# Projection, paged attention and LoRA tail on one core: one value chunk goes to the end of the projection, and the first sequence is set up while it runs

**Profiler page.** How to read it: one execution, slowest core, us unless ns; L and a number is a source line. 1 busy time by engine, 2 the same in 40 slices (tenths; PEclk the granted TensorE clock), 3 DMA queues, 4 the chain that set the end, 5 groups by cost and what they waited for, 6 DMA issues and landing times. The chain is left out here.

```text
span 2391.2 us, 53986 instructions
## 1 busy us (share of the span) xinstructions
PE 2295.1 (96%) x15264; PEld 2069.8 (87%) x15264; DVE 1749.1 (73%) x3873; ACT 1646.7 (69%) x4618; POOL 832.6 (35%) x824
## 2 busy tenths in 40 slices
PE   8999999982998999999999999999996999999998
PEld 7888888872998999999999999999994777777776
DVE  4299999994998999999999999999985322222222
ACT  4488888882897999999989999899985222222221
POOL 0033333332333333333333333333314444544443
PEclk9999999995999999999999999999998999999999
DMA  5234334336998888888888888888858333333331
GB/s 192 93 115 133 115 115 132 115 114 218 312 356 277 303 297 284 293 298 299 295 289 288 297 303 297 289 289 297 299 188 253 98 100 94 102 94 100 98 93 62
DMA packets 422285, 495.31 MB, mean 207 GB/s; under 512 B 39571, under 2 KB 342723, under 8 KB 419654
## 3 DMA queue, kind: packets, MB, share of 16 engines
q1 hardware_dynamic: 376454, 347.21, 44.0%
q0 software_dynamic: 45760, 147.31, 18.7%
HBM read 290.94 MB, written 88.08 MB: 159 GB/s over the span
## 5 line engine op out<-in xcount | busy, mean ns | idle before, releaser
L882 PE MATMUL banks<-a_probsT,a_v 128*128 128x128 f32 x4096 | 542.1, 276 | 6.3 <-ACT a_probsT L739 6.3
L882 PEld LDWEIGHTS banks<-a_probsT,a_v 128*128 128x128 f32 x4096 | 498.5, 192 | 6.5 <-issue 6.5
L705 POOL DMA_INDIRECT a_v<-in_v_rows,a_vrow_now x256 | 259.6, 1014 | 598.1 <-PE banks L896 536.0
L785 DVE TENSOR_TENSOR a_kqlo<-a_kqraw,a_kqhi 128x672 fp32r<-128x672 f32 x512 | 437.0, 854 | 33.2 <-ACT a_kqhi L723 33.2
L795 DVE CUSTOM_DVE_ANT_0 a_scores<-banks,a_mask 128x544 f32<-128x544 f32 x512 | 369.0, 721 | 71.0 <-PE banks L844 53.3
L723 ACT CAST a_kqhi<-a_kqraw 128x672 fp32r<-128x672 f32 x512 | 381.3, 745 | 34.3 <-DMA a_kqraw<-in_k_cacheT 26.5
L732 ACT ACTIVATE a_probs<-a_scores,a_nmax 128x544 f32<-128x544 f32 x512 | 387.5, 757 | 5.5 <-DVE a_nmax L795 2.9
L842 PE MATMUL banks<-a_kqhi 128*128 128x272 f32 x1024 | 339.7, 332 | 51.0 <-DVE a_kqlo L785 50.9
L739 ACT COPY a_probsT<-banks 128x512 f32<-128x512 f32 x512 | 301.2, 588 | 110.8 <-PE banks L858 110.8
L858 PE MATMUL banks<-a_ident,a_probs 128*128 128x128 f32 x2048 | 307.2, 273 | 0.1
L481 PE MATMUL banks<-p_wh,p_xh 128*128 128x512 f32 x768 | 299.7, 390 | 7.6 <-DVE p_wl L338 7.6
(11 more groups left out here) (119 smaller groups left out, 4233.4 us busy)
## 6 DMA issues: line engine op xcount, KB each, us to landing
a_kqraw<-a_kcache SPq DMA_DIRECT2D x880, 128.0 KB
q_scratch<-p_xstage SPq DMA_DIRECT2D x128, 256.0 KB, 2.8
a_kqraw<-q_scratch SPq DMA_DIRECT2D x64, 512.0 KB
o_scratch<-a_oT SPq DMA_DIRECT2D x128, 256.0 KB, 5.8
f_o_raw<-o_scratch SPq DMA_DIRECT2D x128, 256.0 KB, 2.9
a_kqraw<-in_k_cacheT SPq DMA_DIRECT2D x144, 128.0 KB
p_wraw<-in_w_all SPq DMA_DIRECT2D x12, 1024.0 KB, 5.4
v_scratch<-p_vout SPq DMA_DIRECT2D x32, 256.0 KB, 2.0
```

The source lines that it names most:

```text
L705: pool.indirect_dma_start(v[:, par, j, :], None, a["v_rows"], bass.IndirectOffsetOnAxis(ap=vrow_now[:, par, j:j + 1], axis=0))\
L785: dve.tensor_tensor(kqlo[:, n % RING, :].rearrange("d (j s) -> d j s", s=PSIZE), kqraw[:, par, :, n % HK, :], kqhi[:, n % RING, :].bitcast ...
L882: last = pe.matmul(ps[:, OUT_BANK + half, P * place:P * place + P], v[:, b_par, j, D * (n % HK):D * (n % HK) + D], probsT[:, par, j, :], s ...
```

**Old kernel.**

- median of 3 runs: 2394.07 us (2393.81 to 2395.64)
- profiled execution: time, span: 2392.99 us, 2391.2 us
- mean granted TensorE clock: 0.985
- TensorE matmul busy: 2295.1 us (96% of the span)
- VectorE, ScalarE, GpSimd busy: 1749.1 us (73%), 1646.7 us (69%), 832.6 us (35%)
- matmuls of the projection (line 481), three products: 299.7 + 299.5 + 299.5 us in 2304 instructions
- TensorE busy in the tenth slice of 40 (538 to 598 us): two tenths

**Reference program.**

```python
q = (x @ Wq.T).reshape(B, S, 32, 128); k = (x @ Wk.T).reshape(B, S, 8, 128); v = (x @ Wv.T).reshape(B, S, 8, 128)
q, k = rope(rmsnorm(q, q_norm_w), pos), rope(rmsnorm(k, k_norm_w), pos)    # pos = cache_seqlens + arange(S)
k_all = concat(k_cache[block_table], k); v_all = concat(v_cache[block_table], v)
scores = where(key < cache_seqlens or key is new, q @ k_all.T * SCALE, -1e30)
x = x + softmax(scores) @ v_all @ Wo.T
x = x + (x @ base1.T + bias1 + lora1(x)); x = x + lora2(x); x = x + (x @ base3.T + bias3 + 2 * lora3(x))
```

**Patch.** The first value chunk stays first; the second moves from place two to place twelve, behind all query chunks, so the pairs are value/key, key/query, three of query/query, and query/value. The sine tables are used from the second chunk on, and ScalarE computes the sines after the tenth unit of the first chunk instead of after the fifteenth. The rotation of the last queries is done in the loop, beside the last value chunk.

A small class `Early` owns buffers that live through both stages: sequence 0's key and query blocks, lengths and gather rows. While the sine tables are built, angles and sines lie in that key buffer; after that, at the end of the second pair, SyncE's queue loads sequence 0's 16 pages into it, and in the last chunk sequence 0's queries and new keys. Lengths and gather rows are loaded at the start of `project`. ScalarE's table for the exponential is loaded at the end of `project`.

In `attend` the setup of GpSimd is reordered (key positions, then identity), VectorE makes the mask of sequence 0, and clears the rows of the new values after that instead of first. The weight load after the last chunk, whose data were not used, is left out.

```diff
-        PAIRS = (V_CHUNKS + K_CHUNKS + Q_CHUNKS) // 2
-        N_ROT = (PAIRS - 1) * PAIR
+        CHUNKS = V_CHUNKS + K_CHUNKS + Q_CHUNKS
+        PAIRS = CHUNKS // 2
+        LAST = 3
...
+        KINDS = ((None, "v", "k"), ("k", "k", "q"), ("q", "q", "q"), ("q", "q", "v"))
...
+            def load_first_pages():
+
+                sp.wait_ge(sin_done, 1)
+                sp.wait_ge(pages_loaded, 16)
+                sp.load(page, page_numbers[0:1, :])
+                for j in range(NPP):
+                    at = sp.snap(page[j], min_val=0, max_val=PAGES - 1)
+                    sp.dma_start(early.first_blocks[:, j, :, :], a["k_cacheT"][:, bass.ds(at, 1), :, :])\
+                      .then_inc(early.kq_loaded[0], 16)
+
+            def load_first_heads():
+
+                for par in range(2):
+                    sp.wait_ge(stored[par], 16 * N_DUO)
+                sp.dma_start(early.first_blocks[:, NPP + 1:, :, :].rearrange("d g h s -> d (g h s)"),
+                             scratch["q"][0].rearrange("d h s -> d (h s)")).then_inc(early.kq_loaded[0], 16)
+                sp.dma_start(early.first_blocks[:, NPP, :, :], scratch["k"][0]).then_inc(early.kq_loaded[0], 16)
+
             def body(pair, kind):
                 for n in range(PAIR):
                     t, c = n % TILES, n // TILES
-                    if t == 0 and kind * 2 + c >= 1:
+                    if t == 0 and kind * 2 + c >= 1 and not (kind == LAST and c == 1):
...
-                    if n % 2 == 1 and rot_kind(kind, 2 * m):
-                        store(pair, m, rot_kind(kind, 2 * m))
-
+                    if n % 2 == 1 and kind_of(kind, 2 * m) in ("k", "q"):
+                        store(pair, m, kind_of(kind, 2 * m))
+                    if kind == 1 and n == PAIR - 1:
+                        load_first_pages()
+                    if kind == LAST and n == TILES + TILES // 2:
+                        load_first_heads()
+
+            sp.dma_start(page_numbers[:, :], a["block_table"][:, 0:NPP]).then_inc(pages_loaded, 16)
             over_pairs(sp, body)
-            for m in range(-TURN_LAG, 0):
-                store(PAIRS, m, "q")
...
-                        if n == TILES - 2:
+                        if kind == 0 and n == 9:
                             sines()
...
-            for m in range(1 - LAG, 0):
-                normalize(PAIRS, m)
+            act.wait_ge(exponent_ready, 1)
+            act.activation(warm[:, :], minus_half[:, 0:1], ACT.Exp)
...
-            for b in range(2):
-                fetch_pages(2 * b - 1)
-                load_new_v(b, b)
-                load_keys(b, b, 1 - b, a["k_cacheT"])
+            load_new_v(0, 0)
+            fetch_pages(1)
+            load_new_v(1, 1)
+            load_keys(1, 1, 0, a["k_cacheT"])
...
-            dve.memset(v[:, :, GATHERS, :], 0.0).then_inc(zeroed, 1)
-            dve.wait_ge(consts_loaded, 48)
-            dve.tensor_copy(seqlen[:, :], seqlen_i[:, :]).then_inc(setup_done, 1)
-
-            dve.tensor_scalar(vrow[:, :], page_of_row[:, :], float(PSIZE), row_in_page[:, 0:1],
+            dve.wait_ge(early.loaded, 48)
+            dve.tensor_copy(seqlen[:, :], early.seqlen_i[:, :]).then_inc(setup_done, 1)
+
+            dve.tensor_scalar(vrow[:, :], vrow[:, :], float(PSIZE), early.row_in_page[:, 0:1],
                               ALU.mult, ALU.add).then_inc(setup_done, 1)
             dve.wait_ge(setup_done, SETUP_STEPS)
             dve.wait_ge(key_pos_ready, 2)
+            dve.tensor_scalar(mask[:, 0, :], key_pos[:, :], seqlen[:, 0:1], MASKED, ALU.is_ge, ALU.mult)\
+               .then_inc(mask_ready, 1)
+            dve.memset(v[:, :, GATHERS, :], 0.0).then_inc(zeroed, 1)
```

More of the change, by code:

```diff
@@ L82, in build_identity, with __init__, sb, project @@
                       base=0, pattern=[[-1, P]], channel_multiplier=1).then_inc(ready, 1)
-def project(nc, ps, a, scratch):
+class Early:
+    def __init__(self, nc, ctx):
+        def sb(name, shape, dt=F32):
+            return ctx.enter_context(nc.sbuf_tensor("e_" + name, shape, dt))
+        self.first_keys = sb("first_keys", [P, (NPP + 1 + REP) * HK * PSIZE])
+        self.first_blocks = self.first_keys[:, :].rearrange("d (j h s) -> d j h s", h=HK, s=PSIZE)
+        self.seqlen_i = sb("seqlen_i", [P, BATCH], I32)
+        self.vrow = sb("vrow", [P, BATCH * CACHED // P], I32)
+        self.row_in_page = sb("row_in_page", [P, 1])
+        self.kq_loaded = [ctx.enter_context(nc.semaphore(f"e_kq_loaded{par}")) for par in range(2)]
+        self.loaded = ctx.enter_context(nc.semaphore("e_loaded"))
+def project(nc, ps, a, scratch, early):
     with ExitStack() as ctx:
@@ L104, in project, with in_keys @@
         norm_w = sb("norm_w", [P, 2, D])
[L105 to L108, removed]
+        table = TILES * D // 2
+        def in_keys(k):
+            return early.first_keys[:, table * k:table * (k + 1)].rearrange("p (t d) -> p t d", t=TILES)
+        angle, sine, cosine = in_keys(0), in_keys(1), in_keys(2)
+        turns = cosine.bitcast(I32)
+        page_numbers = sb("page_numbers", [1, NPP], I32)
+        warm = sb("warm", [P, 1])
         cos_w = sb("cos_w", [P, 2, TILES, D])
         sin_w = sb("sin_w", [P, 2, TILES, D])
-        square = sb("square", [P, 4, HPC, D])
         ss = sb("ss", [P, 2, 2, HPC])
@@ L131, in project @@
         sines_ready = sem("sines_ready")
+        sin_done = sem("sin_done")
+        pages_loaded = sem("pages_loaded")
         mm_done = sem("mm_done")
@@ L154, in project, with kind_of, duo @@
         TURN_LAG = 3
-        N_DUO = N_ROT // 2
+        N_DUO = (K_CHUNKS + Q_CHUNKS) * TILES // 2
+        KINDS = ((None, "v", "k"), ("k", "k", "q"), ("q", "q", "q"), ("q", "q", "v"))
         block = ctx.enter_context(nc.Block())
         def over_pairs(eng, body):
[L160 to L168, removed]
+            body(0, 0)
+            body(1, 1)
+            with eng.Fori(2, PAIRS - 1) as pair:
+                body(pair, 2)
+            body(PAIRS - 1, LAST)
+        def kind_of(kind, n):
+            return KINDS[kind][n // TILES + 1]
+        def duo(pair, j):
+            return TILES * pair + j - TILES // 2
         @block.sync
@@ L191, in store @@
             def store(pair, j, kind):
-                r = TILES * (pair - 1) + j
-                t, c = 2 * j % TILES, (2 * j % PAIR) // TILES
-                head = c * HPC if kind == "k" else (2 * (pair - 2) + 2 * j // TILES) * HPC
+                t, c = 2 * j % TILES, 2 * pair + 2 * j // TILES
+                head = (c - 1 if kind == "k" else c - 1 - K_CHUNKS) * HPC
                 if not isinstance(head, int):
                     head = sp.snap(head)
-                wait(sp, turned, r + 1)
+                wait(sp, turned, duo(pair, j) + 1)
                 for half in range(2):
@@ L204, in store @@
                       .then_inc(stored[j % 2], 16)
+            page = [sp.alloc_register(f"first_page{j}") for j in range(NPP)]
+            def load_first_pages():
[12 more added lines that the diff above has]
+                sp.dma_start(early.first_blocks[:, NPP, :, :], scratch["k"][0]).then_inc(early.kq_loaded[0], 16)
             def body(pair, kind):
@@ L213, in body @@
                         load_w(chunk, (c + 1) % 2)
-                    if kind == 0:
+                    if kind_of(kind, n) == "v":
                         wait(sp, v_copied, n + 1)
@@ L236, in _ @@
             pool.dma_start(norm_w[:, 1, :], a["q_norm"]).then_inc(consts_loaded, 16)
+            pool.dma_start(early.seqlen_i[:, :], a["seqlen_all"]).then_inc(early.loaded, 16)
+            pool.dma_start(early.vrow[:, :], a["page_of_row"]).then_inc(early.loaded, 16)
+            pool.dma_start(early.row_in_page[:, :], a["row_in_page"]).then_inc(early.loaded, 16)
             pool.memset(minus_half[:, :], -0.5).then_inc(exponent_ready, 1)
@@ L240, in invert_rms @@
             def invert_rms(pair, j):
-                r, par = TILES * (pair - 1) + j, j % 2
+                r, par = duo(pair, j), j % 2
                 pool.wait_ge(mean_sq_ready, r + 1)
@@ L250, in body @@
                 for j in range(PAIR // 2):
-                    if kind > 0:
+                    if kind_of(kind, 2 * j) in ("k", "q"):
                         invert_rms(pair, j)
@@ L260, in split_next @@
                 t, c = n % TILES, n // TILES
-                if t % 3 == 0 and 3 <= t <= 12:
+                if t % 3 == 0 and 3 <= t <= 12 and not (c == 1 and isinstance(pair, int) and pair == PAIRS - 1):
                     kt, par = t // 3 - 1, (c + 1) % 2
@@ L277, in sines @@
                 act.wait_ge(table_step, ANGLE_STEPS)
-                act.activation(sine[:, :, :], angle[:, :, :], ACT.Sin).then_inc(sines_ready, 1)
-                act.activation(cosine, angle[:, :, :], ACT.Sin, scale=0.5).then_inc(sines_ready, 1)
+                act.activation(sine, angle, ACT.Sin).then_inc(sines_ready, 1)
```

(79 more changed lines are left out.)

19 lines of the change are left out of this document (6 added, 13 removed).

**Estimate beforehand.** TensorE was taken to set the pace in the projection and nothing at the seam, where it stood still for 50.48 us. The terms -42.5 + 5 + 7 gave -30.5 us, so 2364 us, range 2350 to 2377.

**Outcome.** Run time went down by 0.88%.

| | before | after |
|---|---|---|
| median | 2393.94 us (4 runs, 2392.45 to 2395.64) | 2373.31 us (4 runs, 2371.63 to 2373.71) |
| ratio | | 0.9912, 95% interval 0.9895 to 0.9929 |
| span of the profiled execution | 2391.2 us | 2371.7 us |
| mean granted TensorE clock | 0.985 | 0.989 |

The kernel is 20.6 us faster. The first fence is the timeline of the seam after the change (start, us, engine, line, operation, idle before and its releaser), the lines that answer to the earlier trace rows.

A forecast was written before the change was run, and what follows sets the result against it.

The forecast's parts named there:

- The seam: Between projection and attention: first score about 8 us after the last matmul instead of 50.5, so 42.5 us less.
- A weight load behind 16 early page loads in one in-order queue: At a projection chunk boundary: ScalarE waits some 10 us for the weight, TensorE's banks hide only part, 7 us lost.
- The start of attention: Sequence 1's keys land at about 27 us, where the eighth unit would ask at about 22: 5 us lost.
- sine tables a whole chunk late: In the projection: tables 43 us late on top of both losses, about 2407 us; chance of slower 0.03.

**Why the prediction was right, and which of its terms were off.**

The predicted time was 2364 us, with 2350 to 2377 as the range; the kernel took 2373.3, so the gain is 20.6 us where 30.5 were forecast. **The main cause of the gain** is that TensorE's standstill between projection and attention fell from 50.5 to 7.6 us, 42.9 us. Most of what stays of it comes from the moved value chunk: with the early keys taken out again and the moved chunk kept (with the early lengths, mask and table load), the kernel still took 18.4 us less than before, against 20.6 with both. There the standstill was 31.3 us, and the block of attention began 3.2 us after the last matmul instead of 19.0, since the rotation of the last queries ran beside the value chunk.

- *The seam.* The prediction added up what would remain behind the last matmul (store and end of the block, key positions, mask, a clearing of 1.76 us, one split) to 8 us and forecast 42.5 us less. Measured: 7.57 us and 42.9. This step was right.
- *A weight load behind 16 early page loads in one in-order queue.* Forecast: ScalarE waits some 10 us for the weight, TensorE loses 7. Measured: ScalarE 8.51 us, TensorE 5.65 us idle, some more at the half clock of 1.2 GHz that the records show around it, and the projection ended 8.7 us later. With the 16 loads issued one per unit the wait was gone and the kernel took 2365.0 us, 30.3 less than before. Mechanism right, size a little small. That the wait came out so close is in part luck: 11.5 us were forecast for the issue of the 16 loads and 5.4 for the landing of the weight, and the trace shows 9.1 and 8.2.
- *The start of attention: the step that was mis-sized.* The prediction let sequence 1's keys land at about 27 us after the last matmul, by adding up the times of their issues, and called the loss 5 us. The last of them was issued at 26.7 us, but they were used at 33.4 us, and the first eight units lost 12.3 us (29.2 against 16.9). So the issues ended where the prediction put the landing, and for the time from the last issue to the landing, here 6.6 us, it names no term. The kernel before showed such a time for sequence 0's keys: their last issue ended at 568.3 us and they were used at 580.0. Adding up issues is no account of the transfers: from 556 to 574 us the transfer engines were busy all the time at 375 GB/s, with values of both sequences, these keys and, issued from 566.9 us on, a part of the key cache and sequence 2's loads. With three quarters of sequence 1's cached values left out, and none of the keys' issues begun sooner, the keys were used at 30.1 us and the eight units took 25.4; with the keys issued ahead of new values 30.6 and 25.8. What the loads issued from 566.9 us on cost them was not tried. Before the change sequence 1's loads ran while TensorE still stood at the seam (from 565.0 to 581.9 us the transfer engines were as full, at 375 GB/s), and no unit waited for its keys.
- *Sequence 0's values*, which the prediction left out, made TensorE wait 4.1 us, and unit 4 came 6.1 us late. But that seems to lie inside the longer wait for the keys. With the keys issued ahead of the new values, a later clearing by VectorE started the gathers 2 us sooner and brought unit 4 forward by 2.1 us; unit 8 came 0.3 us later, and the time moved by 0.5 us. It also put the issue of the keys 1.5 us later, so the two are not cleanly parted.
- *The rest.* Up to unit 80, where the whole key cache must be on chip, another 1.7 us were lost; what ended that wait was not tried. The way in which the time might have ended slower, sine tables a whole chunk late, did not occur: no wait of TensorE for the tables is in the trace.

In sum -42.9 + 8.7 + 12.3 + 1.7 + about 1 behind attention (TensorE's waits for the split weights of the last stage are 21.5 us instead of 20.6) is -19, near the 19.5 us between the two spans.

The early keys are the lesson within the result. They took 23.7 us off the wait for the first score (31.3 us without them, 7.6 with) and were worth 2 us of time, too little to tell from nothing, as each comparison is good to some 4 us: 6 to 9 us went into the projection's stall and 12 into the next sequence's loads, for which the old wait had been the cover. That holds for 16 loads in a row; with the loads spread over 16 units the gain was 30.3 us instead of 20.6, and so the early keys were worth 12 us over the 18.4 without them.

The page "HBM Reference" of the Trainium skill, section "Specifications (TRN2)", says that a core which streams alone measures about 425 GB/s, bounded by its 16 transfer engines. The trace agrees as far as it goes: 375 GB/s in the 18 us in which those engines were full. By that figure, taken as an estimate, no order of issue would have brought the same bytes in less than some nine tenths of the time.

**What to carry to other kernels.**

When a standstill is filled, list what else was running under it: each transfer there becomes the next wait, and is to be priced by bytes over the measured full rate, in the order in which they are needed, not by the time to issue them. An early load in an in-order queue is free only if nothing urgent stands behind it; sixteen issues in a row cost some 8 us here (2373.3 us, against 2365.0 with one per unit, where the wait was gone). And to see what each half of a combined change is worth, take the half out: the more visible one, 23.7 us at the seam, was worth 2 us as first issued, and 12 us once its loads were spread.

**What the runs showed of the hardware.**

GpSimd's copy of 128 x 4 numbers took 0.18 us before the change and 2.78 us after. That it was VectorE's clearing (the memset of 1.76 us) that held it was only half right: in the kernel without early keys the clearing also began 0.26 us after the copy, and the copy took 0.18 us. What differed was a split of VectorE (the subtraction that makes the low parts of the keys), with two inputs in on-chip memory, standing ready behind the clearing; the copy ended at 547.59 us, 0.84 us after the first split had begun at 546.75, and a split of that form takes 0.85 us. With the split ahead of the clearing the copy took 0.79 us. The page "SBUF — State Buffer" of the Trainium skill, section "SBUF: two separate sides", says that VectorE and GpSimd share a port pair as an exclusive lock, also taken by a VectorE operation with two inputs there against a GpSimd operation that reads there. The ends of the copies agree with that: the one of 2.78 us and the one of 0.79 us each end with VectorE's first split (at 547.60 and about 546.0 us by the 0.85 us). The section also says that whichever of the two starts first gets the pair, and by the records the copy of 2.78 us started first, at 544.81 us, 1.94 us ahead of the split, and was held all the same; there the measurement decides. That the split holds the pair while the clearing still runs is argued from these copies, not shown.
